# A fused decoder layer on one core: the second feed-forward product in three fp32r terms, with new orders of work

## The diff under test

w2 is split into w2h and w2l as w1 is, and the hidden layer into hh and hl. ffn2 adds three terms for each of eight slices: hh with w2h, hh with w2l, hl with w2h. ScalarE's hidden writes hr, a ring of two pairs of slices; GpSimd's new h_hi copies a pair to hh (fp32r), VectorE's new h_low subtracts hh from hr into hl; ffn2 waits for that (h_rest) and hidden waits for it before it writes a slot of the ring anew. The splitting of w1 moves from VectorE to GpSimd, and that of w2 joins it: four pieces of 128 x 1024 (split_w), which SyncE loads one after another into the same buffer (load_w), each after the piece before is split. To make room, la, tT, qT and oT have one copy instead of two, and the mask rows mr half the length. The orders of all five engines are new. Of the diff, what changes only names or indices of buffers is left out; of the orders the new ones stand whole, without the lines that they replace.

```diff
-        w2 = sb("w2", [128, 8, 256])
+        w2h = sb("w2h", [128, 8, 256], R)
+        w2l = sb("w2l", [128, 8, 256], R)
...
-        hT = sb("hT", [128, 8, GW])
+        hr = sb("hr", [128, 2, 2, GW])
+        hh = sb("hh", [128, 8, GW], R)
+        hl = sb("hl", [128, 8, GW], R)
...
 # ffn2(n), TensorE
+    pe.wait_ge(w_lo, 4)
     for m in range(8):
-        pe.wait_ge(relu, 8 * (n // GT) + m + 1)
-        i = eng.matmul(bk[:, 0:256], hT[:, m, cols(n)], w2[:, m, :], start=m == 0, stop=m == 7)
+        pe.wait_ge(h_rest, 4 * (n // GT) + m // 2 + 1)
+        for k, (hm, wm) in enumerate(((hh, w2h), (hh, w2l), (hl, w2h))):
+            i = eng.matmul(bk[:, 0:256], hm[:, m, cols(n)], wm[:, m, :], start=m == 0 and k == 0,
+                           stop=m == 7 and k == 2)
...
 # hidden(g, ms), ScalarE
-    act.wait_ge(ffn2_mm, GT * g)
     for m in ms:
+        act.wait_ge(h_rest, 4 * g + m // 2 - 1)
         act.wait_ge(ffn1_mm, 8 * g + m + 1)
-        eng.activation(hT[:, m, :], b_ffn1[g, m][:, 0:GW], ACT.Relu, bias=b1c[:, m:m + 1]).then_inc(relu, 1)
+        eng.activation(hr[:, m // 2 % 2, m % 2, :], b_ffn1[g, m][:, 0:GW], ACT.Relu, bias=b1c[:, m:m + 1]).then_inc(relu, 1)
...
+def h_low(g, j):
+    if not is_group(g):
+        return
+    dve.wait_ge(ffn2_mm, GT * g)
+    dve.wait_ge(h_top, 4 * g + j + 1)
+    eng.tensor_tensor(hl[:, 2 * j:2 * j + 2, :], hr[:, j % 2, :, :], hh[:, 2 * j:2 * j + 2, :].bitcast(F),
+                      ALU.subtract).then_inc(h_rest, 1)
+def split_w(c):
+    pool.wait_ge(ld_w1, DMA * (c + 1))
+    dst = (w1h[:, c, :], w1l[:, c, :]) if c < 2 else (
+        w2h[:, 4 * c - 8:4 * c - 4, :].rearrange("p a b -> p (a b)"),
+        w2l[:, 4 * c - 8:4 * c - 4, :].rearrange("p a b -> p (a b)"))
+    eng.tensor_copy(dst[0], wraw).then_inc(w_hi, 1)
+    pool.wait_ge(w_hi, c + 1)
+    eng.tensor_tensor(dst[1], wraw, dst[0].bitcast(F), ALU.subtract).then_inc(w_lo, 1)
+def h_hi(g, j):
+    if not is_group(g):
+        return
+    pool.wait_ge(ffn2_mm, GT * g)
+    pool.wait_ge(relu, 8 * g + 2 * j + 2)
+    eng.tensor_copy(hh[:, 2 * j:2 * j + 2, :], hr[:, j % 2, :, :]).then_inc(h_top, 1)
+def load_w(c):
+    sp.wait_ge(w_lo, c)
+    src = a["w1"][:, c, :] if c < 2 else a["w2"][:, 4 * c - 8:4 * c - 4, :].rearrange("p a b -> p (a b)")
+    eng.dma_start(wraw, src).then_inc(ld_w1, DMA)
...
 # the new order, TensorE
+for s in PAIRS:
+    gmat(2 * s - 3, 0)
+    query(2 * s - 5)
+    out_proj(2 * s - 4)
+    state_turn(2 * s - 4)
+    cum(2 * s - 1)
+    diff(2 * s - 2, 0)
+    score(2 * s - 5)
+    ffn2(2 * s - 10)
+    p_turn(2 * s - 6)
+    ecum(2 * s - 2)
+    x2_turn(2 * s - 7)
+    gmat(2 * s - 3, 1)
+    ffn2(2 * s - 9)
+    diff(2 * s - 2, 1)
+    tok(2 * s)
+    state_in(2 * s - 3)
+    inter(2 * s - 3)
+    pv(2 * s - 6)
+    y(2 * s - 3)
+    ffn1(s - 4, range(0, 3))
+    x1_turn(2 * s - 4)
+    state_turn(2 * s - 3)
+    bc(s, 0)
+    gmat(2 * s - 2, 0)
+    gate(2 * s - 3)
+    ecum(2 * s - 1)
+    cum(2 * s)
+    if s == 1:
+        keys_values()
+    attn_proj(2 * s - 6)
+    query(2 * s - 4)
+    p_turn(2 * s - 5)
+    out_proj(2 * s - 3)
+    diff(2 * s - 1, 0)
+    diff(2 * s - 1, 1)
+    score(2 * s - 4)
+    ffn1(s - 4, range(3, 6))
+    gmat(2 * s - 2, 1)
+    state_in(2 * s - 2)
+    pv(2 * s - 5)
+    ffn1(s - 4, range(6, 8))
+    tok(2 * s + 1)
+    x1_turn(2 * s - 3)
+    inter(2 * s - 2)
+    y(2 * s - 2)
+    attn_proj(2 * s - 5)
+    gate(2 * s - 2)
+    x2_turn(2 * s - 6)
+    bc(s, 1)
...
 # the new order, ScalarE
+for s in PAIRS:
+    state_turn(2 * s - 5)
+    x1_turn(2 * s - 6)
+    bc(s - 1, 0)
+    cum_top(2 * s - 2)
+    ecum(2 * s - 3)
+    query(2 * s - 6)
+    p_turn(2 * s - 7)
+    exp_diff(2 * s - 3, 0)
+    exp_diff(2 * s - 3, 1)
+    hidden(s - 5, range(3, 6))
+    o_turn(2 * s - 7)
+    p_soft(2 * s - 6)
+    hidden(s - 5, range(6, 8))
+    tok(2 * s - 1)
+    x1_turn(2 * s - 5)
+    u_top(2 * s - 8)
+    bc(s - 1, 1)
+    query(2 * s - 5)
+    cum_top(2 * s - 1)
+    state_turn(2 * s - 4)
+    exp_diff(2 * s - 2, 0)
+    u_top(2 * s - 7)
+    ecum(2 * s - 2)
+    p_turn(2 * s - 6)
+    p_soft(2 * s - 5)
+    exp_diff(2 * s - 2, 1)
+    tok(2 * s)
+    o_turn(2 * s - 6)
+    hidden(s - 4, range(0, 3))
...
 # the new order, VectorE
+for s in PAIRS:
+    ln2_out(2 * s - 8)
+    soft_sub(2 * s - 6, range(0, 2))
+    soft_sub(2 * s - 6, range(2, 4))
+    a_times_g(2 * s - 4, 1)
+    h_low(s - 5, 1)
+    ln1_out(2 * s - 5)
+    state_add(2 * s - 4)
+    ln3_out(2 * s - 11)
+    soft_sum(2 * s - 6)
+    h_low(s - 5, 2)
+    y_decay(2 * s - 4)
+    log_a(2 * s - 1)
+    y_out(2 * s - 4)
+    ln2_stats(2 * s - 7)
+    u_rest(2 * s - 8)
+    a_times_g(2 * s - 3, 0)
+    h_low(s - 5, 3)
+    ln1_stats(2 * s - 4)
+    cum_rest(2 * s - 1)
+    soft_sub(2 * s - 5, range(0, 2))
+    ln2_out(2 * s - 7)
+    soft_sub(2 * s - 5, range(2, 4))
+    p_turn(2 * s - 6)
+    ln3_stats(2 * s - 10)
+    u_rest(2 * s - 7)
+    a_times_g(2 * s - 3, 1)
+    ln1_out(2 * s - 4)
+    soft_sum(2 * s - 5)
+    ln3_stats(2 * s - 9)
+    state_add(2 * s - 3)
+    log_a(2 * s)
+    if s == 0:
+        start_rows()
+    y_decay(2 * s - 3)
+    ln3_out(2 * s - 10)
+    y_out(2 * s - 3)
+    a_times_g(2 * s - 2, 0)
+    ln2_stats(2 * s - 6)
+    h_low(s - 4, 0)
+    cum_rest(2 * s)
+    if s == 1:
+        start_mask()
+        keys_values()
+    p_turn(2 * s - 5)
+    ln1_stats(2 * s - 3)
...
 # the new order, GpSimd
+for s in PAIRS:
+    h_hi(s - 4, 1)
+    h_hi(s - 4, 2)
+    x1_bias(2 * s - 4)
+    h_hi(s - 4, 3)
+    soft_norm(2 * s - 4, range(0, 4))
+    decay(2 * s - 1, 0)
+    if s == 2:
+        split_w(2)
+        split_w(3)
+    ln2_rstd(2 * s - 5)
+    decay(2 * s - 1, 1)
+    x_resid(2 * s - 1)
+    x2_bias(2 * s - 7)
+    ln1_rstd(2 * s - 2)
+    x2_bias(2 * s - 6)
+    x1_bias(2 * s - 3)
+    ln3_rstd(2 * s - 8)
+    decay(2 * s, 0)
+    if s == 1:
+        split_w(0)
+        split_w(1)
+    soft_norm(2 * s - 3, range(0, 4))
+    ln3_rstd(2 * s - 7)
+    h_hi(s - 3, 0)
+    decay(2 * s, 1)
+    ln2_rstd(2 * s - 4)
+    ln1_rstd(2 * s - 1)
+    x_resid(2 * s)
...
 # the new order, SyncE
+for s in PAIRS:
+    load_resid(2 * s - 1)
+    load_x(s + 1)
+    if s == 1:
+        stack_v()
+    if s == 2:
+        load_w(2)
+    store_out(2 * s - 9)
+    store_out(2 * s - 8)
+    load_resid(2 * s)
+    if s == 1:
+        load_w(1)
+    if s == 2:
+        load_w(3)
+    rows(2 * s + 1)
+    rows(2 * s + 2)
+    if s == -1:
+        start_kv()
+        start_weights()
+        load_w(0)
```

More of the change, by code:

```diff
@@ L313, in cum @@
                 pe.wait_ge(la_cp, 4 * n + 4)
-                eng.matmul(bk[:, 0:128], la[:, n % 2, :], tri[:, :], start=True, stop=True).then_inc(cum_mm, 1)
+                eng.matmul(bk[:, 0:128], la[:, :], tri[:, :], start=True, stop=True).then_inc(cum_mm, 1)
             def ecum(n):
@@ L429, in query @@
                         i = eng.matmul(bk[:, 128 * m:128 * m + 128], qw[:, k, 128 * m:128 * m + 128],
[L430 removed]
+                                       tT[:, 128 * k:128 * k + 128], start=k == 0, stop=k == 1)
                 i.then_inc(q_mm, 1)
@@ L483, in attn_proj @@
                 for k in range(2):
-                    i = eng.matmul(bk[:, 0:256], oT[:, n % 2, 128 * k:128 * k + 128], pw[:, k, :], start=k == 0, stop=k == 1)
+                    i = eng.matmul(bk[:, 0:256], oT[:, 128 * k:128 * k + 128], pw[:, k, :], start=k == 0, stop=k == 1)
                 i.then_inc(proj_mm, 1)
@@ L536, in _ @@
             for s in PAIRS:
-                y(2 * s - 4)
-                ffn1(s - 5, range(6, 8))
-                gate(2 * s - 4)
+                gmat(2 * s - 3, 0)
+                query(2 * s - 5)
+                out_proj(2 * s - 4)
                 state_turn(2 * s - 4)
-                x1_turn(2 * s - 5)
-                attn_proj(2 * s - 7)
-                bc(s - 1, 1)
-                out_proj(2 * s - 4)
-                query(2 * s - 5)
                 cum(2 * s - 1)
-                x2_turn(2 * s - 8)
-                p_turn(2 * s - 6)
-                inter(2 * s - 3)
-                gmat(2 * s - 3, 0)
                 diff(2 * s - 2, 0)
                 score(2 * s - 5)
-                state_in(2 * s - 3)
-                pv(2 * s - 6)
+                ffn2(2 * s - 10)
+                p_turn(2 * s - 6)
+                ecum(2 * s - 2)
+                x2_turn(2 * s - 7)
                 gmat(2 * s - 3, 1)
-                x1_turn(2 * s - 4)
-                ecum(2 * s - 2)
-                ffn2(2 * s - 10)
-                gmat(2 * s - 2, 0)
+                ffn2(2 * s - 9)
                 diff(2 * s - 2, 1)
                 tok(2 * s)
+                state_in(2 * s - 3)
+                inter(2 * s - 3)
+                pv(2 * s - 6)
                 y(2 * s - 3)
-                gate(2 * s - 3)
-                attn_proj(2 * s - 6)
-                query(2 * s - 4)
-                x2_turn(2 * s - 7)
-                ffn2(2 * s - 9)
```

(51 more changed lines are left out.)

107 lines of the change are left out of this document (23 added, 84 removed).

## The computation

```python
x = _layernorm(x + mamba2(x))                       # 16 heads, state 64, causal
x = _layernorm(x + cross_attention(x, ctx, mask))   # 16 heads, 77 context rows
h = relu(x @ W1 + b1)                               # 256 -> 1024
x = _layernorm(x + h @ W2 + b2)                     # 1024 -> 256
```

## Where the time went without the edit

| | us |
|---|---|
| time, median of 3 runs | 738.28 (737.31 to 738.47) |
| profiled execution | 738.45 |
| its span, first to last instruction | 736.7 |
| TensorE busy | 688.5 |
| VectorE busy | 509.0 |
| ScalarE busy | 488.4 |
| GpSimd busy | 332.8 |

### One profiled run, no edit

One profiled execution on the slowest core, in us unless ns is written; L12 is line 12 of the kernel. 1 busy time (PEld: TensorE's weight loads), 2 busy tenths in 40 slices (PEclk: granted clock), 3 DMA queues, 4 the chain that ended last, 5 costly groups with the idle time before them and its releaser, 6 DMA issues.

```text
span 736.7 us, 21679 instructions
## 1 busy us (share of the span) xinstructions
PE 688.5 (93%) x8522; PEld 589.9 (80%) x8522; DVE 509.0 (69%) x1264; ACT 488.4 (66%) x1234; POOL 332.8 (45%) x606
## 2 busy tenths in 40 slices
...
DMA packets 24432, 20.44 MB, mean 28 GB/s; under 512 B 8511, under 2 KB 23180, under 8 KB 24076
## 3 DMA queue, kind: packets, MB, share of 16 engines
...
## 4 chain that ended last, share of the span: by engine, by line
PE 77%; ACT 13%; DVE 4%; issue 4%; POOL 0%; DMA 0%; SPq 0%; POOLq 0%; DVEq 0%; ACTq 0%
PE bank L514 15%; PE bank L504 12%; PE bank L348 8%; PE bank L292 5%; PE bank L461 4%; PE bank L409 4%; ACT E L646 4%; PE bank L484 4%; PE bank L429 4%; PE bank L362 3%; PE bank L335 2%; ACT L601 2%; PE bank L304 2%; ACT L646 2%; PE bank L276 2%
## 5 line engine op out<-in xcount | busy, mean ns | idle before, releaser
L1050 POOL TENSOR_SCALAR st<-st 128x1 f32<-128x1 f32 x96 | 21.4, 223 | 270.7 <-DVE st L888 270.7
L514 PE MATMUL bank<-w,hT 128*128 128x256 f32 x512 | 116.2, 380 | 0.0
L1081 POOL TENSOR_TENSOR P<-P,rc 128x308 f32<-128x308 f32 x128 | 89.3, 729 | 44.8 <-DVE rc L952 44.8
L514 PEld LDWEIGHTS bank<-w,hT 128*128 128x128 f32 x512 | 94.9, 190 | 11.8 <-issue 0.2
L646 ACT ACTIVATE E<-bank 128x512 f32<-128x512 f32 x128 | 67.8, 600 | 35.5 <-PE bank L335 35.3
L834 DVE TENSOR_TENSOR E<-bank,E 128x512 f32<-128x512 f32 x128 | 81.3, 677 | 4.3 <-POOL E L1041 3.2
L348 PE MATMUL bank<-Cc,Bc 64*128 64x128 f32 x1024 | 75.3, 286 | 7.0 <-ACT E L646 2.4
L1041 POOL TENSOR_SCALAR_AFFINE_SELECT E<-E 128x508 f32<-128x508 f32 x128 | 80.1, 649 | 0.0
L348 PEld LDWEIGHTS bank<-Cc,Bc 64*128 64x128 f32 x1024 | 63.5, 189 | 19.9 <-issue 8.6
L716 ACT ACTIVATE hT<-bank,b1c 128x256 f32<-128x256 f32 x128 | 58.5, 487 | 29.3 <-PE bank L504 28.5
L939 DVE TENSOR_REDUCE mx<-bank 128x4 f32<-128x308 f32 x128 | 60.1, 470 | 10.2 <-PE bank L447 9.3
...
## 6 DMA issues: line engine op xcount, KB each, us to landing
...
RB<-DL SPq DMA_DIRECT2D x128, 4.0 KB
w<-in_w SPq DMA_DIRECT2D x1, 1024.0 KB, 7.7
hT<-in_w SPq DMA_DIRECT2D x1, 1024.0 KB, 10.3
...
```

The source lines that it names most:

```text
L514: i = eng.matmul(bk[:, 0:256], hT[:, m, cols(n)], w2[:, m, :], start=m == 0, stop=m == 7)
L1081: eng.tensor_tensor(v, v, rc[:, n % 2, 4 * j:4 * j + 4].unsqueeze(2).to_broadcast([128, 4, S]), ALU.mult).then_inc(p_norm, 1)
```

## A guess before measuring

TensorE was taken to bound the steady part. From the profiled 738.45 us, product -18.4, waits -8 and start +1 gave 713.05, against the median 712.9, so 713 us; forecast itself 705 to 720, range 697 to 731.

## On the chip

New time over old: 0.9773, so faster.

| | before | changed |
|---|---|---|
| time, median | 737.79 us (736.99 to 738.47) | 720.71 us (720.53 to 722.02) |
| ratio, with 95% interval | | 0.9773 (0.9756 to 0.9790) |
| profiled execution: its time, its span | 738.45, 736.7 us | 722.02, 720.3 us |
| tok(14) to tok(30), an eighth of it: mean length of a pair | 42.60 us | 41.26 us |

The change wins 17.1 us; 713 was predicted, with a range of 697 to 731. The last line of the table is the start of the tok block of tile 30 less that of tile 14 on TensorE's timeline: 593.0 - 252.2 before, 581.1 - 251.0 now, each divided by 8.

What follows compares the result with a forecast made beforehand.

Steps and rivals of the forecast that it cites:

- The product: Second feed-forward product on TensorE: 3.46 us a tile becomes 2.88 in fp32r, 0.576 less, over 32 tiles 18.4 us gained.
- The waits: TensorE's waits in the steady part: new orders cut 1.7 us a pair to about 1.0; 0.5 taken, 16 pairs, -8 us.
- (a): score(2s-5) waits for out_proj(2s-4)'s bank, which VectorE empties after a_times_g and a subtraction: 0.3 us late.
- (b): score(2s-4) waits for its bank behind VectorE's ln2_stats, a subtraction, cum_rest and p_turn: 0.4 us late.
- (c): gmat(2s-1,0), first of the next round, waits for attn_proj(2s-5)'s bank, behind y_out on VectorE: 0.25 us.
- (d): gmat(2s-3,1) on TensorE waits for soft_sub's banks: 0 to 0.1 us.
- a pair between 41.0 and 41.8 us: Sign named in advance for the steady part's two-tile period; above 42.4 us would prove the forecast wrong.
- The split: Hidden layer, each pair: four GpSimd copies of 0.65 us and four VectorE subtractions of 0.80, covered in the sum.
- The start: VectorE's w1 split goes, -5.0 us; GpSimd's pieces and loads delay decay(3,1) by 6: sum +1 us, -5 to +12.
- only the product's gain arrives: Rival, chance 0.22: new bank waits behind VectorE's queue, pieces costing 6 to 10 us, or shared SBUF access: about 725 us.
- The slower rival: Chance 0.11: subtractions slow GpSimd's soft_norm from 2.7 to 5.40 us every pair, delaying a_times_g: 748 us.
- Nearly all waits go: Rival, chance 0.15: another 0.7 to 1.2 us a pair of TensorE's waits vanish, 694 to 702 us.

Runs made afterwards that it cites:

- e1: Kernel before with old orders and buffers; only the second product in three fp32r matmuls, low parts left out, no copies or subtractions: 719.76 us.
- e5: Changed kernel without GpSimd's copies and VectorE's subtractions; Relu writes the rounded hidden layer directly, its low part left out: 719.35 us.
- e4: Changed kernel without VectorE's four subtractions a pair; the third term uses the rounded hidden layer again: 719.79 us.
- e11: Changed kernel with two of the second product's three terms, the one with the low part of the weight left out: 717.05 us.
- e2: Whole change but with the five engines' old orders from the kernel before, new steps put in between: 732.80 us.
- e8: Whole change in the old orders, with the two pieces of w2 split later, behind x_resid on GpSimd: 724.51 us.
- e3: Changed kernel with three of the four weight pieces loaded ahead of their split into other buffers idle in the start: 718.76 us.
- e9: Changed kernel with early loads of weight pieces, and the two pieces of w2 split half a round later, behind decay(4,1): 720.24 us.

## Afterwards

### Why the prediction was right, and where its terms were not

**The product (-18.4).** Right in mechanism and size: 18.0 us alone (e1). In the changed kernel a block is 3.0 us.

**The waits (-8).** This step failed. The waits themselves fell as forecast, but the pair did not get shorter by as much. Windows of e1, which has the old orders, and of the changed kernel, with the same number of matmuls but one (columns as in the windows above):

```profile
160.00:580.00 420.00, 408.43 (x5532) 362.18 (x5529) 313.80 (x782) 307.64 (x777) 207.63 (x380) 1.00 0.07 22
160.00:580.00 420.00, 413.97 (x5533) 364.97 (x5526) 336.79 (x826) 313.55 (x780) 244.10 (x424) 1.00 0.07 22
```

TensorE is idle 11.6 us in e1 and 6.0 in the changed kernel, or 1.14 and 0.59 of a pair: 0.55 less, where 0.5 was taken. But the pair falls by 0.18 us only (41.44 to 41.26), since TensorE's busy time in a pair rises from 40.3 to 40.7 us. The prediction laid the new order out with the start-to-start times of the old blocks; they did not stay as they were. The turns of x2, two matmuls each, in e1 and in the changed kernel, each with the block behind it:

```profile
402.11 0.38 PE L494 MATMUL bank<-ident,x 128*128 128x128 f32 x2
402.32 1.25 PE L462 MATMUL bank<-ident,P 128*128 128x128 f32 x10
...
411.17 0.40 PE L496 MATMUL bank<-ident,x 128*128 128x128 f32 x2
411.68 1.16 PE L351 MATMUL bank<-Cc,Bc 64*128 64x128 f32 x16
```

In e1 such a turn holds TensorE for 0.14 to 0.22 us from tok(14) to tok(30), in the changed kernel for 0.31 to 0.79. Whether the other block behind it costs this, or a short wait that the modelled ends of matmuls hide, is not shown. Over 16 pairs 0.18 us is 2.9 of the 8. Without the split it would be 41.44 - 41.06 = 0.38 a pair (e1 to e5); the split takes 0.20 of it back. The rest is lost at the two ends: by the traces the changed kernel is 2.0 us behind e1 at tok(14) and loses 1.1 more from tok(30) to the end. (A round does not hold quite the same blocks in both orders, so this division is rough.) Beyond the product the prediction had -8 and +1; from e1 to the changed kernel it is +0.95 in all (719.76 to 720.71), no more than the intervals leave open.

The places were half right: score does wait for ln1_stats, L443 for x L882, but 0.28 us a pair where (a) and (b) were put at 0.7, and 0.23 of it stays without the subtractions (e4). (a) to (c) were priced as if each lateness added up, and they do not: the next stretch is TensorE's own (e4). (d), at 0 to 0.1, is one of the two waits that hold as soon as TensorE gets faster (e11).

The sign "a pair between 41.0 and 41.8 us" came true with some luck. The row that stood for a pair, 42.97 us, was a long one; less 1.15 for the product and 0.5 for the waits it gives 41.3. The mean before is 42.60, which gives 40.95, and 41.26 was measured.

**The split.** Its operations are cheaper than taken (0.61 and 0.68), and its cover held: 1.4 us in all (e5). What it would cost without cover was not said sharply enough: with the old orders 13 us (e2), 8.3 of them through one residual behind two pieces, the rest behind tok(30) (e8).

**The start (+1, from -5 to +12).** The first block of the second product starts at 160.1 instead of 162.1 us: -2.0; in e1, which keeps the old start of w1, it is 161.8. The pieces delay decay(3,1) by 3.3 us, not 6, as the load and the two pieces are shorter; what their loads cost in the time is about 2 us, not clear of the noise (e3), and moving the last two pieces wins nothing more (e9). Whether the 5.0 us of VectorE's old split came back was not tested alone.

**The single buffers and the end.** The end cost about 0.5 us, within what was said. No run tests the single buffers alone; in the trace of the changed kernel TensorE waits 1.2 us in all for ScalarE's copy into tT and 0.4 for that into qT, so close to nothing, as was said.

**The rivals.** 720.7 lies nearer to "only the product's gain arrives" (725) than to the forecast, and as a sum that rival is what came: product -18, all else +1. Its mechanism is not: neither did VectorE's queue with the subtractions make waits of that size (e4), nor did the pieces cost 6 to 10 us (e3, e9), nor did the shared access to SBUF cost 11 us (without copies and subtractions the whole is 1.4 shorter, e5). That access does show. GpSimd's rows beside the subtractions at 398.36 and 404.69 (softmax scaling x4, select x2):

```profile
398.52 2.99 POOL L1089 TENSOR_TENSOR P<-P,rc 128x308 f32<-128x308 f32 x4 [0.50 <-DVE rc L950]
...
401.84 1.24 POOL L1049 TENSOR_SCALAR_AFFINE_SELECT E<-E 128x508 f32<-128x508 f32 x2
...
404.26 1.69 POOL L1049 TENSOR_SCALAR_AFFINE_SELECT E<-E 128x508 f32<-128x508 f32 x2
```

Two selects take 1.24 us alone and 1.69 beside the subtraction; four scalings 2.99 instead of the 2.67 at 75.78 us in the start. The subtraction at 710.27 takes 1.22 us beside a bias addition that GpSimd began at 710.19. This agrees with the Trainium skill, SBUF — State Buffer, section Who interferes with whom: whichever of the two starts second waits for the first. The rival's error was in who pays. Only 17 of the 64 subtractions begin while a GpSimd instruction is under way, and GpSimd has 17 us of idle a pair. The 15 with no GpSimd instruction beside them take 0.68 to 0.69 us, as much as the median of all, 0.679; five of the 64 take over 0.8. The slower rival needed soft_norm 2.1 us longer in each pair; it is 0.3 longer. "Nearly all waits go" is out: 0.59 us of idle a pair is left, half of the old. "The product does not get faster" is out by e1.
